# One unit's PSUM tiles exchanged, and three stretches of VectorE's order rearranged, in a fused 1x1 / temporal / 1x1 convolution

**Profiler page.** One profiled execution on the slowest core, in us unless ns is written; L12 is line 12 of the kernel. 1 busy time (PEld: TensorE's weight loads), 2 busy tenths in 40 slices (PEclk: granted clock), 3 DMA queues, 4 the chain that ended last, 5 costly groups with the idle time before them and its releaser, 6 DMA issues.

```text
span 2032.9 us, 23439 instructions
## 1 busy us (share of the span) xinstructions
PE 2008.6 (99%) x8832; PEld 1657.5 (82%) x8832; DVE 1766.1 (87%) x2507; ACT 738.7 (36%) x942; POOL 1.9 (0%) x10
## 2 busy tenths in 40 slices
PE   7999999999999999999999999999999999999998
PEld 5788888888888888888888888888888888888877
DVE  7998898988988989889889898898888988988985
ACT  5434244243343442433424324334244243342430
POOL 0000000000000000000000000000000000000000
PEclk9999999999999999999999999999999999999999
DMA  9588959789498895999989998979969689497874
GB/s 208 68 134 95 110 92 113 119 79 132 78 108 122 72 135 89 98 127 63 122 99 100 133 78 104 100 104 113 105 92 98 129 88 114 90 115 115 77 57 83
DMA packets 1068417, 211.33 MB, mean 104 GB/s; under 512 B 1065232, under 2 KB 1067280, under 8 KB 1068304
## 3 DMA queue, kind: packets, MB, share of 16 engines
q1 hardware_dynamic: 1068160, 209.78, 91.0%
q10 hardware_dynamic: 144, 0.05, 0.0%
HBM read 107.00 MB, written 102.76 MB: 103 GB/s over the span
## 4 chain that ended last, share of the span: by engine, by line
PE 95%; DVE 3%; SPq 1%; issue 0%; DMA 0%; ACT 0%; ACTq 0%; DVEq 0%
PE o_ps L301 17%; PE o_ps L303 17%; PE o_ps L302 17%; PE w_ps L284 8%; PE w_ps L286 8%; PE w_ps L285 8%; PE z_ps L284 6%; PE z_ps L286 6%; PE z_ps L285 6%; DVE yd L589 1%; DVE q_lo L529 1%; DVE xs L601 0%; DMA xs<-w_dram 0%; SPq L205 0%; DVE wc_lo L606 0%
## 5 line engine op out<-in xcount | busy, mean ns | idle before, releaser
L589 DVE SCALAR_TENSOR_TENSOR yd<-yd,params 128x448 f32<-128x448 f32 (+2 forms) x1176 | 647.4, 609 | 0.0
L301 PE MATMUL o_ps<-q_hi,w_hi 128*128 128x512 f32 x1568 | 610.1, 389 | 3.1 <-DVE q_lo L595 3.1
L303 PE MATMUL o_ps<-q_hi,w_lo 128*128 128x512 f32 x1568 | 610.0, 389 | 0.0
L302 PE MATMUL o_ps<-q_lo,w_hi 128*128 128x512 f32 x1568 | 610.0, 389 | 0.0
L356 ACT ACTIVATE q_hi<-yd 128x1024 fp32r<-128x1024 f32 x194 | 202.9, 1058 | 610.8 <-DVE yd L556 354.8
L601 DVE SCALAR_TENSOR_TENSOR xs<-o_ps,params,xs 128x512 f32<-128x512 f32 x392 | 291.8, 745 | 119.9 <-PE o_ps L303 119.9
L301 PEld LDWEIGHTS o_ps<-q_hi,w_hi 128*128 128x128 f32 x1568 | 294.3, 188 | 64.8 <-issue 2.0
L303 PEld LDWEIGHTS o_ps<-q_hi,w_lo 128*128 128x128 f32 x1568 | 294.4, 188 | 61.1
L302 PEld LDWEIGHTS o_ps<-q_lo,w_hi 128*128 128x128 f32 x1568 | 294.3, 188 | 61.0
L284 PE MATMUL w_ps<-q_hi,wc_hi 128*128 128x512 f32 x784 | 307.8, 393 | 11.9 <-DVE q_lo L529 11.9
L286 PE MATMUL w_ps<-q_hi,wc_lo 128*128 128x512 f32 x784 | 306.3, 391 | 0.0
(11 more groups left out here) (37 smaller groups left out, 1091.4 us busy)
## 6 DMA issues: line engine op xcount, KB each, us to landing
xs<-x_dram SPq DMA_DIRECT2D x272, 256.0 KB, 5.2
out_dram<-xs SPq DMA_DIRECT2D x272, 256.0 KB, 5.7
xs<-x_dram SPq DMA_DIRECT2D x16, 240.0 KB, 4.0
out_dram<-xs SPq DMA_DIRECT2D x16, 240.0 KB, 7.4
xs<-x_dram SPq DMA_DIRECT2D x16, 224.0 KB, 4.0
out_dram<-xs SPq DMA_DIRECT2D x16, 224.0 KB, 8.0
xs<-x_dram SPq DMA_DIRECT2D x16, 208.0 KB, 3.8
out_dram<-xs SPq DMA_DIRECT2D x16, 208.0 KB, 7.9
```

Of the source, the lines that this page charges most:

```text
L301: nc.tensor.matmul(o, hi, q_hi[:, n % 2, j, :], start=(j == 0), stop=False)
L302: nc.tensor.matmul(o, hi, q_lo[:, n % 2, j, :], start=False, stop=False)
L303: last = nc.tensor.matmul(o, lo, q_hi[:, n % 2, j, :], start=False, stop=(j == MB - 1))
L589: nc.vector.scalar_tensor_tensor(d, yd[:, Y_OF[q], c, of], taps[:, m, tap:tap + 1], d, ALU.mult, ALU.add).then_inc(sides_done[q], 1)
```

**Old kernel.**

| | before |
|---|---|
| time, median of 3 (lowest, highest) | 2034.69 us (2033.84, 2036.0) |
| profiled execution: its own time; span | 2034.9 us; 2032.9 us |
| granted TensorE clock, mean | 0.999 |
| PE busy, matmuls | 2008.6 us (99%), x8832 |
| DVE (VectorE) busy | 1766.1 us (87%) |
| ACT (ScalarE) busy | 738.7 us (36%) |
| mean DMA rate, share of queue 1 | 104 GB/s, 91.0% |
| mean of a 128x512 matmul of `o_ps` (end modelled; they overlap) | 389 ns |

**Task.**

```python
# x (128, 1024, 14, 14) f32 : 16 clips of 8 frames, 1024 channels
y = jnp.einsum('nchw,oc->nohw', x, w1[:, :, 0, 0]) + b1[None, :, None, None]        # 1024 -> 512
z = y.reshape(B, T, IC, H, W).transpose(0, 3, 4, 2, 1).reshape(B * H * W, IC, T, 1)
out = _dwconv_t(z, wb1, bb1) + _dwconv_t(z, wb2, bb2) + _dwconv_t(z, wb3, bb3) + _dwconv_t(z, wb4, bb4)
# depthwise over the 8 frames, 1, 3, 5 and 7 taps, zero padded
out = out.reshape(B, H, W, IC, T).transpose(0, 4, 3, 1, 2).reshape(BT, IC, H, W)
out = jnp.einsum('nihw,oi->nohw', out, w2[:, :, 0, 0]) + b2[None, :, None, None]     # 512 -> 1024
return x + out
```

**Patch.** Unit 0's first two products (y of the lower hidden half) go to the PSUM tiles `z_ps` instead of `w_ps`, the next two to `w_ps` instead of `z_ps`, and the waits that guard the tiles follow. In the head VectorE makes the low part of S1 between the two halves of the first T. In pair 0 both sums of T4 go ahead of the side taps 3 to 5 of D11; S4 is summed after T1 is split instead of in the middle of the pair, and its high and low parts are made after that. At the end, the last pair's side taps of D21 and unit a's `split_d` come ahead of `add_y22`, ScalarE's `split_d` of unit a ahead of `begin_y12`, and `add_out` of a's blocks 4 to 7 comes behind b's `split_d`.

```diff
-            product(A11_B11, 0, 0, w_ps, first=True)
-            product(A12_B21, 1, 1, w_ps, starts=False, first=True)
-            product(S1_T1, 0, 0, z_ps, first=True)
-            product(A22_T4, 3, 2, z_ps, starts=False, first=True)
+            product(A11_B11, 0, 0, z_ps, first=True)
+            product(A12_B21, 1, 1, z_ps, starts=False, first=True)
+            product(S1_T1, 0, 0, w_ps, first=True)
+            product(A22_T4, 3, 2, w_ps, starts=False, first=True)
...
                 if p == 0:
-                    of_pair(A11_B11, z_ps, first_y, MH)
-                    of_pair(A12_B21, w_ps, first_y, 0)
+                    of_pair(A11_B11, z_ps, first_y, 0)
+                    of_pair(A12_B21, w_ps, first_y, MH)
@@ scalar
-                first_y_of(1, c, w_ps, Y_A, 0)
+                first_y_of(1, c, z_ps, Y_A, 0)
-                first_y_of(3, c, z_ps, Y_B, MH)
+                first_y_of(3, c, w_ps, Y_B, MH)
...
                     split_sum(S2_T2, S2, 2)
-                    split_sum(S4_B22, S4, 4)
...
                 split_t(p, S1_T1, 1)
                 begin_y21(p, 1)
+                if p == 0:
+                    split_sum(S4_B22, S4, 4)
                 split_x(operand_of(p, S4_B22), b(p), 1, 0)
...
+                else:
+                    for m in range(MB):
+                        split_d(a(p), m)
                 begin_y12(p, 0)
                 begin_y12(p, 1)
...
-            for m in range(MB):
-                split_d(a(PAIRS - 1), m)
@@ vector, head
-            for h in range(2):
-                nc.vector.tensor_tensor(yd[:, T_AT[h], :, :], x_half(0, 0, h), x_half(0, 1, h),
-                                        ALU.subtract).then_inc(t_ready, 1)
+            nc.vector.tensor_tensor(yd[:, T_AT[0], :, :], x_half(0, 0, 0), x_half(0, 1, 0),
+                                    ALU.subtract).then_inc(t_ready, 1)
             split_sum(S1_T1, S1)
+            nc.vector.tensor_tensor(yd[:, T_AT[1], :, :], x_half(0, 0, 1), x_half(0, 1, 1),
+                                    ALU.subtract).then_inc(t_ready, 1)
@@ vector, pair 0
                     sum_t(p, S3_T3, 1)
-                    dve.wait_ge(s_ready[2], 1)
-                    nc.vector.tensor_tensor(S4, A12, S2, ALU.subtract).then_inc(s_ready[4], 1)
                     add_out(ua, 2)
...
                 if first:
+                    sum_t(p, A22_T4, 0)
                     add_out(ua, 6)
-                    split_sum(S4_B22, S4)
+                    sum_t(p, A22_T4, 1)
+                    add_out(ua, 7)
                     side(p, D11, 3)
-                    add_out(ua, 7)
                     side(p, D11, 4)
...
                 side(p, D11, 5)
...
                 split_t(p, S1_T1, 1)
+                if first:
+                    dve.wait_ge(s_ready[2], 1)
+                    nc.vector.tensor_tensor(S4, A12, S2, ALU.subtract).then_inc(s_ready[4], 1)
                 add_y21(p, 0)
                 split_x(p, S4_B22, 0)
                 add_y21(p, 1)
                 split_x(p, S4_B22, 1)
+                if first:
+                    split_sum(S4_B22, S4)
                 side(p, D21, 0)
+                if last:
+                    break
@@ vector, behind the last pair
             p = PAIRS - 1
-            for n in range(2, len(SIDE_TAPS)):
-                side(p, D21, n)
-            for m in range(MB):
-                split_d(a(p), m)
+            side(p, D21, 1)
+            side(p, D21, 2)
+            side(p, D21, 3)
+            split_d(a(p), 0)
+            side(p, D21, 4)
+            split_d(a(p), 1)
+            side(p, D21, 5)
+            split_d(a(p), 2)
+            split_d(a(p), 3)
+            add_y22(p, 0)
+            add_y22(p, 1)
             add_y12(p, 0)
             add_y12(p, 1)
...
-            add_out(a(p), 4)
-            add_out(a(p), 5)
-            add_out(a(p), 6)
-            add_out(a(p), 7)
             for m in range(MB):
                 split_d(b(p), m)
+            for k in range(4, KB):
+                add_out(a(p), k)
             for k in range(KB):
                 add_out(b(p), k)
```

More of the change, by code:

```diff
@@ L751, in _ @@
                     add_out(ub, 4)
-                sum_t(p, A22_T4, 0)
-                if not first:
+                    sum_t(p, A22_T4, 0)
                     add_out(ub, 5)
-                sum_t(p, A22_T4, 1)
-                if not first:
+                    sum_t(p, A22_T4, 1)
                     add_out(ub, 6)
@@ L771, in _ @@
                 split_x(p, S4_B22, 1)
+                if first:
+                    split_sum(S4_B22, S4)
                 side(p, D21, 0)
+                if last:
+                    break
                 add_y22(p, 0)
-                if not last:
-                    split_x(p + 1, A11_B11, 0)
+                split_x(p + 1, A11_B11, 0)
                 add_y22(p, 1)
-                if not last:
-                    split_x(p + 1, A11_B11, 1)
+                split_x(p + 1, A11_B11, 1)
                 side(p, D21, 1)
             p = PAIRS - 1
-            for n in range(2, len(SIDE_TAPS)):
-                side(p, D21, n)
-            for m in range(MB):
-                split_d(a(p), m)
+            side(p, D21, 1)
[9 more added lines that the diff above has]
+            add_y22(p, 1)
             add_y12(p, 0)
@@ L790, in _ @@
             side(p, D22, 1)
+            side(p, D22, 2)
             add_out(a(p), 0)
-            side(p, D22, 2)
             side(p, D22, 3)
+            side(p, D22, 4)
             add_out(a(p), 1)
-            side(p, D22, 4)
             side(p, D22, 5)
+            side(p, D12, 0)
             add_out(a(p), 2)
-            side(p, D12, 0)
             side(p, D12, 1)
+            side(p, D12, 2)
             add_out(a(p), 3)
-            side(p, D12, 2)
             side(p, D12, 3)
-            add_out(a(p), 4)
             side(p, D12, 4)
             side(p, D12, 5)
-            add_out(a(p), 5)
-            add_out(a(p), 6)
-            add_out(a(p), 7)
             for m in range(MB):
                 split_d(b(p), m)
+            for k in range(4, KB):
+                add_out(a(p), k)
             for k in range(KB):
```

**Estimate beforehand.** TensorE was taken as the bound, never waiting between head and tail. Head -0.2, unit 3's load +6.5, half-clock matmuls +1 and tail -1.4 sum to +5.9 us: 2040.6 us, range 2035.0 to 2044.5.

**After the run.** New time over old: 1.0073, so slower.

| | before | after |
|---|---|---|
| time, median (lowest, highest) | 2034.26 us (2033.81, 2036.0), 4 runs | 2049.76 us (2048.24, 2051.57), 4 runs |
| ratio after / before, 95% interval | | 1.0073 (1.0058 to 1.0088) |
| profiled execution: its own time; span | 2034.9 us; 2032.9 us | 2049.7 us; 2047.6 us |
| granted TensorE clock, mean | 0.999 | 0.995 |
| PE busy | 2008.6 us | 2015.6 us |

The change makes the kernel 15.5 us slower. PE's busy time rises by 7.0 us with the same 8832 matmuls (a matmul at half clock is shown with 0.79 to 0.63 us instead of 0.39), its idle time by 7.7 us, and the two make the 14.7 us by which the span grows.

The account below looks back on a forecast made before the run.

Parts of the forecast that it names:

- PE's order binds: Between head and tail TensorE never waits, so only PE idle time removed or added there counts; added time is not regained.
- Head: Pair 0's start: VectorE, busy without a break up to 82.8 us, keeps T4's product near 84.0; about -0.2 us.
- Load of unit 3: Pair 0 into pair 1: S4's later low part delays this load by 20 us; +6.5 us, plus about +1 us half-clock matmuls.
- Nothing for unit 4: Loads after unit 3's: the forecast's sum has no term for unit 4's load.
- The rival: Unit 3's load, alone on the queues, moves at 205 to 276 GB/s, landing in time: about 2033.5 us; within 0.2% given 22%.
- Tail: Kernel's end: unit a's first low part of d is ready in time, -1.4 us; unit b's gap of 1.6 us stays.

**Why the prediction was right in its direction and too small.**

The main cause of the outcome is that S4's low part is made 21 us later, at 96.7 instead of 75.7 us, and that SyncE's list lets the load of unit 3, the store of unit 0 and the load of unit 4 start only behind it. TensorE then stood still 5.9 us for unit 3 and 3.9 us for unit 4. With nothing but that load held back in the old kernel (from 77.1 to 95.5 us), the time rose from 2034.07 to 2047.17 us; with S4 and T4 in their old places and the rest of the change kept, it was 2033.24 us.

- **PE's order binds, and idle time added to it is not won back: right.** PE was 15.79 us late at 156 us and 15.80 us late in the last pair, 1800 us later.
- **Head, -0.2 us, since VectorE's unbroken list holds T4's product near 84.0: the wrong sign in the profiled execution.** That product started at 84.59 instead of 84.21, 0.38 us later. VectorE's list was not unbroken: it waited 0.60 us for PE at 65.43. Ahead of it PE had run at a granted clock of 0.50 from 47.8 to 51.0 us, behind gaps of 1.44 and 0.50 us at the start of conv2 of unit 0. That is chance in part: in an execution with the same lists of the compute engines, where only SyncE stored unit 0 ahead of unit 3's load, the clock stayed at 1.00 there, VectorE did not wait, and T4's product began at 83.77. With pair 0's order put back it was 83.93. As forecast, what PE gained from the exchanged tiles ended in a longer gap ahead of that product (2.88 us instead of 2.42). The forecast thus lies between what single executions show, and the term is small either way.
- **Load of unit 3 about 20 us late, +6.5 us with S4's product and +1 us of half-clock matmuls: right mechanism, 1.2 us too small.** The load started 21.0 us late. PE was 9.10 us late at conv2 of unit 1, where 7.3 had been forecast: 0.38 of it is the head, 7.15 came up to pair 1's first product (forecast 6.5) and 1.57 from there on, at half clock (forecast 1). Two things were missed. The parts of x came about 1.3 to 2.4 us later than forecast: ScalarE took up three of them, behind a wait for the load, at 104.28, 107.98 and 115.44 (forecast 103, 106.5 and 113). The load itself began at 98.07 instead of 97.4, and each part took 0.8 to 1.7 us longer from there than the bytes of the old rates had given. And PE may not start A11's product when its first half is there: it also waits for the y12 copy, which is behind the second half's split in ScalarE's list. So PE started it only at 109.67, behind 5.9 us of idle time. The last part of x had been split at 117.76 and PE reached it at 118.01, so by this trace the late parts alone would have cost nearly as much. (Two slips in the forecast's own figures are small: the rates give 15.4 us for the fourth part, not 15.7, and 113 + 1.06 + 1.2 is 115.3, not 115.6.)
- **Nothing for unit 4: the step that failed.** The sum had no term for what stands behind the load in SyncE's list. Unit 4's load starts 20.4 us late (123.65 against 103.28), VectorE waits 2.83 us for it ahead of pair 1's first T3 sum, and from conv2 of unit 1 to conv2 of unit 2 PE loses another 6.69 us (a gap of 3.87 us, seven half-clock matmuls behind it, and smaller ones). Storing unit 0 ahead of unit 3's load took the kernel from 2049.76 to 2044.38 us and cut that 6.69 to 1.57; the 1.57 left is VectorE's list, still 10 us behind from unit 3.
- **The rival, that the load runs at 205 to 276 GB/s and lands in time: did not happen.** The changed kernel's queues moved 134 to 168 GB/s from 100 to 120 us.
- **Tail, -1.4 us, with b's gap of 1.6 us staying: right in kind, a little too large.** Conv2 of the last a began 1.73 us earlier against the last S4 product, but waited 0.6 us more inside (between its matmuls from 1997.35 on 0.84 us instead of 0.23) since the third and fourth low parts of d came late, which leaves about 1.0 us at the last matmul.

Put together from the traces: 9.10 + 6.69 for units 3 and 4, less 1.0 for the tail, is 14.8 us, the growth of the span (14.7). The prediction had 7.3 + 0 - 1.4 = 5.9.

**What to carry to other kernels.**

Before an instruction moves later, follow everything that waits for it, also in the list of the engine that issues transfers: there a late semaphore moves not one load but the whole row of stores and loads behind it, and each has its own time to spare. For each of them compare the arrival in the trace with the first instruction that needs it: here, as estimated from a run that held the load back by half as much, some 6 us of an 8.3 us delay of unit 4 were spare, a 20 us delay was not, and PE never caught up. Where a gate must be late, transfers that do not need it go ahead of it in the list: storing unit 0 first gave 5.4 of 15.5 us back.

**What the runs showed of the hardware that was not expected.**

- Behind the gaps of 5.9 and 3.9 us in the changed kernel, the first seven matmuls started about 0.43 us apart (0.59 behind the very first) instead of 0.23, at a granted clock of 0.51 and 0.50, which is the lower of the two levels (1.2 and 2.4 GHz), and the two lots cost about 1.5 us each; with the load alone held back it was 12 and 14 matmuls and 2.5 and 2.9 us behind shorter gaps (4.8 and 3.4 us). The lower clock does not follow from the length of a gap: near 38 us PE had the same gap of 2.73 us in two executions whose compute engines run the same lists, and only the second went to the lower clock behind it (granted 0.50 from 37.8 to 40.8 us, against 1.00 from 37.9 to 40.9 us). Gaps of 1.44 and 0.50 us close together near 47 us were followed by the lower clock in the changed kernel (0.50) and not in the run with unit 0 stored first (1.00), again with the same lists of the compute engines. PE's timeline near 38 us in the kernel before, then with unit 3's load held back by half as much (which starts only at 86 us):
```profile
37.98 0.50 PE L284 MATMUL z_ps<-q_hi,wc_hi 128*128 128x512 f32 x1 [2.73 <-ACT yd L369]
38.32 0.40 PE L285 MATMUL z_ps<-q_lo,wc_hi 128*128 128x512 f32 x1
```
```profile
37.82 0.79 PE L285 MATMUL z_ps<-q_hi,wc_hi 128*128 128x512 f32 x1 [2.73 <-ACT yd L370]
38.41 0.63 PE L286 MATMUL z_ps<-q_lo,wc_hi 128*128 128x512 f32 x1
38.84 0.63 PE L287 MATMUL z_ps<-q_hi,wc_lo 128*128 128x512 f32 x1
```
  The Trainium skill, "TensorE: Matmul & The Clock Gate", section "Wait — 56ns, not 53.3ns?", states a start-to-start time of 426.7 ns for 512 columns at 1.2 GHz and 215.7 ns at 2.4 GHz; the trace agrees with the first (0.43 us) and has 0.227 us for the second.
- A part of x is usable later than the bytes on the queues suggest. Summed from the rates (7, 152, 154 GB/s from 95 us on), unit 3's first 0.52 MB had moved by about 103.2 and the second by 106.7, and ScalarE, waiting for nothing else, started at 104.28 and 107.98, an estimated 1.1 and 1.3 us later. The Trainium skill, "DMA: Bandwidth & Descriptors", section "Anatomy of one DMA — SWDGE (gpsimd) path", puts most of a fixed cost of about 2 us into the confirmation that the last byte has landed; that section is on transfers from GpSimd and these are SyncE's, and the lag here points the same way, without showing the mechanism.
